# Product keys: order of the first token loads, the output table's load, the first low half and the square-root table

## The diff under test

Four edits. The sync engine asks for the second pair's tokens before it asks for the output table, instead of after. VectorE makes the first pair's low half before the second pair's norm. ScalarE runs one more square root, whose result nobody reads, at the end of its program in the first attention, and another at the end of its program in the product-key stage.

```diff
@@ -95,7 +95,10 @@
             act.wait_ge(a_ready, k + 1)
             act.activation(root[:], a[:], ACT.Sqrt).then_inc(root_ready, 1)
 
-    return on_vector, on_scalar
+    def table(act):
+        act.activation(root[:], a[:], ACT.Sqrt)
+
+    return on_vector, on_scalar, table
@@ -539,6 +542,8 @@
             steps(act, step)
             if route:
                 route.exps(act, LAST_BATCH)
+            else:
+                sqrt_table(act)
@@ -993,7 +998,6 @@
             sp.dma_start(x[:], pair_of(x_in, 0)).then_inc(x_loaded, 16)
             for dst, src in ((ident, ident_d), (identh, identh_d), (iota8, iota8_d), (iota, iota_d)):
                 sp.dma_start(dst[:], src).then_inc(consts, 16)
-            sp.dma_start(up[:], up_d).then_inc(up_loaded, 16)
@@ -1007,6 +1011,7 @@
             load(1)
+            sp.dma_start(up[:], up_d).then_inc(up_loaded, 16)
             load(2)
             residual(0)
@@ -1341,8 +1347,8 @@
             norm(0)
+            split(0, 0)
             norm(1)
-            split(0, 0)
             winners(0, 0)
             split(1, 1)
             step(0, 0, before=False)
```

More of the change, by code:

```diff
@@ L198, in attention @@
             "av_ready", "sum_inv", "o_ready", "out_ready", "res_done", "stats"))
-        scale_dve, scale_act = row_scale(nc, ctx, mv, scale, False, tag + "_ln")
+        scale_dve, scale_act, sqrt_table = row_scale(nc, ctx, mv, scale, False, tag + "_ln")
         NCONST = 4 + (4 if rope else 1) + (1 if mask is not None else 0) + (2 if route else 0)
@@ L983, in product_key_experts @@
         out_ready, summed, stats = sem("out_ready"), sem("summed"), sem("stats")
-        scale_dve, scale_act = row_scale(nc, ctx, mv, scale, True, "pe_ln")
+        scale_dve, scale_act, sqrt_table = row_scale(nc, ctx, mv, scale, True, "pe_ln")
         STEPS = 13
```

## The program it belongs to

```python
def _L0_ffn_ref(x, w_q, keys, expert_down, expert_up, norm_w):   # x: layer norm of the tokens
    xn = _rmsnorm(x, norm_w)
    q = (xn @ w_q.T).reshape(b, t, H, 2, DK)                     # H = 8, DK = 128
    sim1 = jnp.einsum('bthd,hkd->bthk', q[..., 0, :], keys[:, :, 0, :])
    sim2 = jnp.einsum('bthd,hkd->bthk', q[..., 1, :], keys[:, :, 1, :])
    s1, i1 = jax.lax.top_k(sim1, K)                              # K = 8 of 64
    s2, i2 = jax.lax.top_k(sim2, K)
    all_sc = (s1[..., :, None] + s2[..., None, :]).reshape(b, t, H, K * K)
    fs, pk = jax.lax.top_k(all_sc, K)
    fi = jnp.take_along_axis(all_idx, pk, axis=-1)               # all_idx = i1 * 64 + i2
    hidden = jax.nn.gelu(jnp.einsum('btd,bthkd->bthk', xn, expert_down[fi]), approximate=False)
    hidden = hidden * jax.nn.relu(fs)
    return jnp.einsum('bthk,bthkd->btd', hidden, expert_up[fi])
```

## The kernel as it stood

| | us |
|---|---|
| median of 3 runs | 1774.57 (1773.08 to 1776.31) |
| the profiled execution, its own time | 1773.8 |
| its span in the trace | 1772.1 |
| TensorE busy in the span | 1630.9 (92%) |
| VectorE busy | 1324.0 (75%) |
| ScalarE busy | 674.8 (38%) |

### Its profile

How to read it: one execution, slowest core, us unless ns; L and a number is a source line. 1 busy time by engine, 2 the same in 40 slices (tenths; PEclk the granted TensorE clock), 3 DMA queues, 4 the chain that set the end, 5 groups by cost and what they waited for, 6 DMA issues and landing times. The chain is left out here.

```text
span 1772.1 us, 46118 instructions
## 1 busy us (share of the span) xinstructions
PE 1630.9 (92%) x18004; PEld 1372.5 (77%) x18004; DVE 1324.0 (75%) x5007; ACT 674.8 (38%) x1826; POOL 132.9 (7%) x181
## 2 busy tenths in 40 slices
PE   2999995899999999999999999999977799999577
PEld 1899993688888888888888888788866688888445
DVE  5566773888888888888888788788892677787544
ACT  1877993422123113213212212312201577766322
POOL 2000000000000000000000000000000211114334
PEclk7999997999999999999999999999988799999779
DMA  8211113000111011011010000000001213223131
GB/s 267 83 47 57 57 52 140 7 2 17 16 32 26 9 32 32 3 31 32 3 32 27 10 18 26 27 2 13 15 2 50 38 56 102 91 80 94 60 118 59
DMA packets 67383, 82.68 MB, mean 47 GB/s; under 512 B 16316, under 2 KB 59014, under 8 KB 66647
## 3 DMA queue, kind: packets, MB, share of 16 engines
q1 hardware_dynamic: 55286, 58.53, 11.7%
q0 software_dynamic: 7712, 16.88, 3.2%
q10 hardware_dynamic: 4160, 4.19, 0.7%
HBM read 59.32 MB, written 25.30 MB: 48 GB/s over the span
## 5 line engine op out<-in xcount | busy, mean ns | idle before, releaser
L1086 PE MATMUL pe_ps_o<-pe_up,pb_hid 128*128 128x256 f32 x2048 | 449.9, 381 | 1.4 <-DVE pb_hid L1301 1.4
L1086 PEld LDWEIGHTS pe_ps_o<-pe_up,pb_hid 128*128 128x128 f32 x2048 | 388.0, 191 | 53.5 <-DVE pb_hid L1301 1.6
L1063 PE MATMUL pe_ps_h<-pe_x_hi,pb_halves 128*128 128x256 f16 x2048 | 357.5, 274 | 1.1 <-ACT pb_hid L1156 1.1
L1156 ACT ACTIVATE pb_hid<-pe_ps_h,pb_back 128x512 f32<-128x512 f32 x256 | 175.9, 687 | 417.2 <-PE pe_ps_h L1063 417.1
L1063 PE MATMUL pe_ps_h<-pe_x_lo,pb_halves 128*128 128x256 f16 x1024 | 279.6, 273 | 0.0
L501 ACT ACTIVATE a_pr<-a_ps_s,a_mx 128x77 f32<-128x77 f32 x1024 | 240.4, 361 | 22.2 <-DVE a_mx L575 20.7
L1301 DVE TENSOR_TENSOR pb_hid<-pb_hid,pe_ps_w 128x512 f32<-128x512 f32 x256 | 164.5, 684 | 100.0 <-PE pe_ps_w L1076 99.5
L1063 PEld LDWEIGHTS pe_ps_h<-pe_x_hi,pb_halves 128*128 128x128 f16 x2048 | 200.5, 98 | 29.7 <-ACT pb_hid L1156 1.4
L399 PE MATMUL a_ps_v<-a_vals_bd,a_pT 128*128 128x136 f32 x1280 | 190.0, 279 | 0.5 <-ACT a_pT L492 0.5
L575 DVE TENSOR_REDUCE a_mx<-a_ps_s 128x4 f32<-128x308 f32 x256 | 121.8, 476 | 91.8 <-PE a_ps_s L373 91.6
L1076 PEld LDWEIGHTS pe_ps_w<-pe_cols,pe_rows 64*128 64x128 f16 x8192 | 131.8, 97 | 69.3 <-issue 69.3
(11 more groups left out here) (240 smaller groups left out, 2147.9 us busy)
## 6 DMA issues: line engine op xcount, KB each, us to landing
slots_d<-in_blank SPq DMA_DIRECT2D x8, 520.0 KB, 10.2
pb_halves<-in_x ACTq DMA_DIRECT2D x4, 1024.0 KB, 14.8
a_xa<-in_x POOLq DMA_DIRECT2D x32, 128.0 KB, 2.3
a_xr<-in_x SPq DMA_DIRECT2D x32, 128.0 KB, 2.1
pb_hid<-in_down SPq DMA_DIRECT2D x1, 4096.0 KB, 18.4
x<-a_xo SPq DMA_DIRECT2D x32, 128.0 KB, 1.7
pe_x<-x SPq DMA_DIRECT2D x16, 256.0 KB, 10.3
pe_up<-in_up SPq DMA_DIRECT2D x1, 4096.0 KB, 13.9
```

The costliest lines, as they stand in the source:

```text
L1063: last = pe.matmul(ps_h[:, g % 2, j, :], w_part[:, c, f, :], x_part[:, p, c, :], start=(c == 0 and n == 0), stop=(c == DC - 1 and n == 2))
L1086: last = pe.matmul(ps_o[:, q, :], hid[:, p, f, q * P:(q + 1) * P], up[:, f, :], start=(f == 0), stop=(f == NF - 1))
L1156: act.activation(hid[:, p, 2 * g:2 * g + 2, :], ps_h[:, g % 2], ACT.Gelu, scale=back[:, 0:1]).then_inc(hid_ready, 1)
```

## Expected

The prediction took the serial chain before TensorE's nearly unbroken work in the product-key stage as the bound. Gains of 9.2 and 1.0 us sum to 10.2, from 1774.6 to 1764.4 us, range 1762.0 to 1767.5.

## Measured

Faster: a run takes 0.58% less time than it did.

The kernel with the change takes 1764.47 us (1763.3 to 1765.58) against 1774.57 us (1773.08 to 1776.31), each the median of 5 runs: a ratio of 0.9942, 95% interval 0.9927 to 0.9957, or 10.1 us less. The profiled execution took 1764.47 us, with a span of 1762.8 us. TensorE's busy time is as before (1631.5 us against 1630.9), VectorE's too (1323.6 against 1324.0): no work went away, waiting did.

What follows compares the result with a forecast made beforehand.

Steps and rivals of the forecast that it cites:

- Main cause: Product-key stage start: a serial chain up to the first similarities sets the start, and whatever it loses comes off the end.
- The wait of 9.2 us: Product-key start: with the low half first, the similarity matmuls start at about 298.3 instead of 307.52 us, 9.2 us gained.
- The tokens ahead of the table are needed for the last part: Product-key start: with tokens first, the second norm ends before VectorE is wanted for the winners, so nothing is given back.
- How long the tokens take: Product-key start: a token load issued without the 4 MB output table ahead of it takes 2.8 us to land.
- The table load, 1.0 us: Product-key start: the 1.28 us table load moves into the wait for the last stores, gaining 1.0 us.
- The second attention, counted as zero: Second attention's start: the table load hides nothing, as the first normalisation waits 0.97 us for the mask's DMA; zero gain.
- The forecast's way to slower: Output table's transfer delays instruction fetches or the third pair by over 10 us, ending near 1776 us; slower chance 0.02.

## Looking back

### Why the prediction was right

**Main cause, confirmed.** The kernel became 10.1 us faster because the product-key stage starts its similarities 10.2 us earlier. Before, VectorE, whose instructions run in program order, stood in the second pair's norm for 10.99 us, waiting for tokens queued behind the 4 MB output table, while the finished transposes of the first pair waited for it to make the low half. That load took 10.9 us from issue to landing behind the table, and 2.8 to 4.3 ahead of it. From VectorE's first instruction in the stage to the first similarity matmul it took 18.35 us before and 8.12 after, and from there to the first matmul of the weights 36.02 in both. With the two order edits alone the kernel took 1764.49 us against 1774.51.

**The wait of 9.2 us, confirmed.** The forecast took the gap between the end of ScalarE's copy (297.55 us) and the low half's start as the gain: 8.6 us of waiting for the tokens, and 0.65 for the second norm itself. With both order edits and no square roots, the first similarity came 9.19 us earlier.

**The tokens ahead of the table are needed for the last part, confirmed.** With the low half first but the tokens still behind the table, the similarities were as early, but VectorE waited 7.85 us in the second norm ahead of the winners, the first matmul of the weights came 7.7 us earlier than before, where both order edits together gained 9.3, and the kernel took 1766.97 us. With the tokens first and the low half still last, it took 1766.88. No run of these two falls into the range of the runs with both edits (1763.3 to 1765.62).

**How long the tokens take, in part mis-sized, without harm.** The forecast used 2.8 us for a token load. With the table issued 0.4 us behind it, the load took 4.3 us with the whole change and with the tokens alone moved, but 2.8 with both order edits and no square roots. What makes the difference is not shown. With the low half made first, the second norm is no longer in front of anything urgent, so 1.5 us more cost nothing there; with the tokens alone moved it is, and the 6.6 us gained there already contain it.

**The table load, 1.0 us, right in this order only.** Beside both order edits, moving the load of the square-root table out of the way shortens the way to the first similarity by 1.04 us (9.16 to 8.12). Alone it changed nothing (1774.13 against 1774.51 us, ratio 0.9989 to 1.0008), since the tokens behind the output table ended last: the first normalisation came 1.02 us sooner, and the wait behind it grew from 10.99 to 12.30 us. In the times even the first case is not seen: 1764.47 us with, 1764.49 without. From the first matmul of the weights to the start of the second attention the six profiled kernels took 1022.7 to 1024.8 us with nearly the same work in it, and the interval of each ratio is 1.7 us or more to either side, so 1 us drowns; the sum of 10.2 us meeting the measured 10.1 so closely is partly luck. With the order edits alone the same sum gives 9.2 us, and the times gave 10.0. That the load costs a microsecond of the whole time stays a reading of the timeline.

**The second attention, counted as zero, consistent but not isolated.** The forecast held that the first normalisation there waits for the mask's DMA whatever the table load does. The load left the stage's start, and that wait grew from 0.97 to 2.37 us. The run with the square roots alone was not faster.

**The forecast's way to slower, not seen.** The output table's transfer now runs under the first code of VectorE and TensorE. The forecast feared late instructions or a late third pair; the 36.02 us from the first similarity to the first matmul of the weights, unchanged, leave no room for either. The transfer took 13.7 us instead of 13.9, so the table landed by about 308.6 us, and its first product starts at 370.9. The load of the third pair's tokens did slow down, from 2.7 to 9.7 us, but it was issued at 299.58 and the tokens were used at 329.85, so nothing waited for them.

**The queue.** The Trainium skill, "DMA: Bandwidth & Descriptors", section "Queues, rings and completion order", says that the sync engine owns one ring on each DMA engine and that descriptors are consumed in ring order. By that rule a small load issued behind a large one waits for it; the traces agree, with a wait of 10.99 us behind the table and 4.38 with the table behind the tokens (in the same order on VectorE), and a load of 10.9 us against 4.3.

### What to carry to other kernels

At the start of a stage, find the first instruction of the limiting engine and follow each of its inputs back; then look at what stands ahead of each producer in its engine's program order, because an unrelated wait there delays it in full. Ask for what the first steps need before a large table that is used tens of microseconds later. When two edits shorten branches that meet, measure them together and apart: their gains overlap, and a small term can be worth nothing until the longer branch is cut.

### What the runs showed of the hardware that was not expected

In one of the six traces TensorE's granted clock rose early, and the first weights came about a microsecond sooner for it. With the two extra square roots alone, the clock rose in the middle of the first tile's similarities: matmuls of 512 columns followed each other every 0.43 us (1.2 GHz) up to 311.47 and every 0.22 us (2.4 GHz) from 311.79.

```profile
310.62 0.63 PE L1052 MATMUL pe_ps_s<-pb_fold_hi,pe_x_lo 128*128 128x512 f16 x1
311.05 0.63 PE L1052 MATMUL pe_ps_s<-pb_fold_lo,pe_x_hi 128*128 128x512 f16 x1
311.47 0.48 PE L1052 MATMUL pe_ps_s<-pb_fold_hi,pe_x_hi 128*128 128x512 f16 x1
311.79 0.38 PE L1052 MATMUL pe_ps_s<-pb_fold_hi,pe_x_lo 128*128 128x512 f16 x1
312.01 0.38 PE L1052 MATMUL pe_ps_s<-pb_fold_lo,pe_x_hi 128*128 128x512 f16 x1
```

In the other five traces, before and after among them, the first eleven at least of the first tile's twelve ran at the lower clock. TensorE's idle time ahead of them doesn't tell the traces apart: it was 12.45 us where the clock rose early, and 11.15 before and 1.96 after the change where it did not. So in that run the first similarity started 0.28 us later than before, counted from the stage's start, and the first matmul of the weights still came 0.93 us earlier (53.44 us against 54.37): the clock's doing, not the edit's. It did not last: by the start of the second attention the same trace was 0.8 us behind the kernel before (1078.20 us from the stage's start against 1077.42).
